# The stage behind attention 2: ring pieces in its last group, one list for shared expert and experts, and indirect DMA for the chosen rows

## The chip, the cores and the metric

The kernel runs on one core of a Trainium2 chip. The metric is the device time of one execution in microseconds (us). TensorE (PE) multiplies matrices, VectorE (DVE) and ScalarE (ACT) work on vectors, GpSimd (POOL) does further vector work and issues some DMAs, SyncE (SP) issues the others. Every engine works through its own queue in order and waits on semaphores for the others.

## The reference

2048 tokens of 256 features (E) go through one gated layer with two attentions and a mixture of experts, and a second one with an attention and a dense network. Cut to what the change touches:

```python
def xattn(x, ctx):                                   # layer 0
    a = layernorm(x + relu(attend(x, x, x, masked) @ Wo1 + bo1)) * g1 + b1           # attention 1
    c = relu(attend(ctx, ctx, a) @ Wo2 + bo2)                                        # attention 2
    c = layernorm(c + c) * g2 + b2
    f = relu(c @ Wf + bf)
    return layernorm(c + f) * g3 + b3
def moe(h):                                          # h: normalised x
    shared = layernorm(silu(h @ sw1.T + sb1) * (h @ sw2.T + sb2)) @ sw3.T + sb3
    rows = h[index_b, index_t]                       # 512 chosen rows
    top = argmax(sigmoid(rows @ eg_w.T + eg_b) + exp_bias)                           # one of 8 experts
    weights = softmax([sigmoid(rows @ sg_w.T + sg_b), score[top]])
    expert = expert_mlp[top](rows)                   # as shared, with weights of its own
    shared[index_b, index_t] = shared[index] * weights[0] + expert * weights[1]
    return shared
x = x + tanh(g_xattn[0]) * xattn(layernorm(x), ctx)
x = x + tanh(g_ffn[0]) * moe(layernorm(x))
x = x + tanh(g_xattn[1]) * (attend(layernorm(x), ctx) @ Wo + bo)                     # attention 3
x = x + tanh(g_ffn[1]) * dense_network(layernorm(x))
```

Attention has 16 heads of 16 features; the context has 1601 tokens.

## The kernel before

**Tiling.** The tokens are four chunks (`NC`) of 512, each of four row tiles (`R`) of 128. The 16 heads are four groups (`NG`). A unit (a, g, qc) of attention is one group of heads and one chunk of queries; run 1 has the 32 units of attentions 1 and 2 (0 to 15, 16 to 31), run 2 the 16 of attention 3.

**Order in attention.** `Plan` writes one order by hand for all engines. A unit needs the row maxima of its scores first: PE computes raw scores tile by tile into a ring of three PSUM banks (4, 5, 6), DVE reduces each bank to a maximum (`row_max`), and these tiles are spread over the steps of the units ahead of their own. When a unit has all of its maxima, PE transposes them (`turn_max`), DVE splits them into three bf16 parts (`split_max`), and SP stores them and loads them back as rows of the queries (`scr_m`). Then come the unit's own scores, ACT's exponentials and PE's product with the values, step by step. `where[step]` lists which further pieces stand behind a step. In attention 1's last group such pieces are there already: B1 (`B1_o`, `B1_wo`, `B1_norm`, `B1_x`, `B1_q`) is the output projection, normalisation and next queries, chunk by chunk, each through a bank of the ring.

**Behind attention 2.** All of attention 2 ends first (`normed_1`). Then:
- DVE makes the one-hot map `which` (L1536, 16 compares of 128 x 512).
- A loop of two trips, with two chunks ("lanes") in each, does B2 (the product with `wo2`, relu, normalisation, the product with `wf`, normalisation, update of x, normalisation) and the shared expert (`sw12`, silu, normalisation, `sw3`). PE's products are L944 with the bias L947, its transposes L919, the shared expert's last product L1163 with L1165. ACT moves the transposes to SBUF and does relu and silu, POOL does reciprocal roots (`rs`, L665) and copies (L695, L736), DVE statistics and scalings.
- The chosen rows are gathered by 64 products with `which` (L1172); gate; experts' products (L1188, L1216), of which DVE selects each row's expert with a one-hot column (`picked`, L1613).
- POOL and DVE make a second map `where_to` (L741), and 128 products (L1228, in halves) bring the results back to their tokens.
- A loop of two trips makes the queries of attention 3 (Q3), and SP stores them in three bf16 parts.
- SP loads keys, values and queries of attention 3's first group (L517, L520, L527), each behind all of Q3. Attention 3 begins with a head: 52 tiles of its first unit and 14 of the second, then the maximum's trip, then scores.

The experts' weights are loaded by SP behind `normed_1`.

## Time and profile before

| | us |
|---|---|
| median of 3 runs | 2651.78 |
| the runs | 2646.77 to 2655.57 |
| the profiled execution | 2640.62 |
| its span | 2638.6 |
| attention 2's units 29, 30, 31 in it | 38.3, 34.5, 27.1 |
| last value of attention 2 to first maximum of attention 3 stored | 508.4 |

Durations of single instructions and stretches come from the profiled execution. A fp32 product of PE stands in the trace as two records, so that x4 there are two instructions. A window's row gives its length, the busy time of each engine (with the count of records), the clock that PE was granted as a share of 2.4 GHz, and the share and rate of DMA.

### The profile page before, as it was taken

What the parts mean: (1) busy time and instruction counts of PE and PEld (TensorE: products, weight loads), DVE (VectorE), ACT (ScalarE), POOL (GpSimd) and SP (SyncE); (2) the same over time, 40 slices, a digit from 0 to 9 for tenths busy, and PEclk for the clock granted to TensorE, in tenths of its full rate; (3) what the DMA queues carried; (4) which work ended last, traced back from release to release, by engine and by line L of the source; (5) the groups of instructions that cost most, each with busy time, mean ns of one, the idle gap of its engine ahead of it and who ended that gap; (6) DMA issues with size and microseconds to landing.
All of it is one profiled execution on the core that took longest, in us unless ns stands there. A gap on an engine that the chain in (4) does not pass through costs nothing.

```text
span 2638.6 us, 34314 instructions
## 1 busy us (share of the span) xinstructions
PE 2332.1 (88%) x12290; PEld 924.0 (35%) x12290; DVE 1822.1 (69%) x3506; ACT 1202.6 (46%) x1297; POOL 166.6 (6%) x117
## 2 busy tenths in 40 slices
PE   5679999998999999999995759773999999999898
PEld 3433333333333333333333434350233333332455
DVE  6379888887778888888825241544898899886122
ACT  2224555554346666666651111010566666667211
POOL 2320000001110000000001011012000000000000
PEclk8879999999899999999986668785899999999899
DMA  7844040420032040400010000005400404000100
GB/s 224 216 156 57 2 66 13 55 41 19 19 59 43 2 65 2 59 8 2 1 49 0 0 0 0 0 24 88 65 2 1 66 2 65 1 2 2 36 16 16
DMA packets 83873, 101.96 MB, mean 39 GB/s; under 512 B 10875, under 2 KB 67586, under 8 KB 83338
## 3 DMA queue, kind: packets, MB, share of 16 engines
q1 hardware_dynamic: 83722, 99.89, 19.2%
q8 instruction: 102, 1.67, 0.3%
q14 instruction: 49, 0.40, 0.1%
HBM read 65.72 MB, written 34.14 MB: 38 GB/s over the span
## 4 chain that ended last, share of the span: by engine, by line
PE 75%; DVE 14%; issue 5%; DMA 2%; ACT 1%; SPq 1%; POOL 1%; DVEq 0%; POOLq 0%; ACTq 0%
PE ps L1056 20%; PE ps L1036 18%; PE ps L1122 16%; DVE mxb L1421 6%; PE ps L1252 3%; PE ps L944 2%; PE ps L1261 2%; PE ps L947 1%; PE ps L1228 1%; PE ps L1172 1%; PE ps L969 1%; PE ps L1066 1%; PE ps L977 1%; DMA scr_v<-arena 1%; SPq L527 1%
## 5 line engine op out<-in xcount | busy, mean ns | idle before, releaser
L1421 DVE TENSOR_REDUCE mxb<-ps 128x1 f32<-128x512 f32 (+4 forms) x2304 | 1353.4, 646 | 176.2 <-PE ps L1036 154.9
L832 ACT ACTIVATE arena<-ps 128x1024 f32<-128x1024 f32 (+4 forms) x1152 | 1077.4, 985 | 783.4 <-PE ps L1122 646.7
L1036 PE MATMUL ps<-arena 96*128 96x512 bf16 (+2 forms) x2688 | 781.7, 347 | 102.0 <-DVE mxb L1421 45.9
L1122 PE MATMUL ps<-arena 99*128 99x512 bf16 (+3 forms) x2304 | 663.4, 372 | 0.6
L1056 PE MATMUL ps<-arena 128*32 128x512 f32 (+4 forms) x4608 | 596.7, 590 | 1.2 <-ACT arena L832 1.2
L1036 PEld LDWEIGHTS ps<-arena 96*128 96x128 bf16 x2688 | 216.1, 98 | 722.9 <-issue 613.4
L1122 PEld LDWEIGHTS ps<-arena 99*128 99x128 bf16 (+1 forms) x2304 | 216.4, 99 | 229.8 <-ACT arena L832 34.8
L1056 PEld LDWEIGHTS ps<-arena 128*32 128x32 f32 (+1 forms) x4608 | 90.7, 108 | 192.2 <-issue 171.2
L919 PE MATMUL ps<-identf,hb 128*128 128x128 f32 x112 | 23.8, 383 | 87.5 <-DVE hb L1299 67.6
L773 ACT ACTIVATE xT<-ps 128x1024 f32<-128x1024 f32 x14 | 14.3, 1025 | 174.8 <-PE ps L919 174.8
L665 POOL TENSOR_TENSOR rs<-ve,mhalf 128x4 f32<-128x4 f32 x33 | 34.9, 1058 | 919.9 <-DVE ve L1484 488.6
L1252 PE MATMUL ps<-xT,arena 128*128 128x512 f32 x192 | 86.2, 610 | 1.2 <-ACT xT L773 1.2
L695 POOL COPY hb<-o_sb 128x1024 f32 x4 | 4.6, 1161 | 1217.3 <-DVE rec L1528 1213.2
L1449 DVE COPY accS<-ps 128x512 f32<-128x512 f32 x48 | 33.0, 688 | 63.1 <-PE ps L1056 61.8
L1689 DVE TENSOR_TENSOR arena<-arena,ps 128x512 f32<-128x512 f32 x24 | 16.5, 689 | 61.5 <-ACT arena L896 61.5
L1039 PE MATMUL ps<-mask_qk,identb 128*128 128x128 bf16 x256 | 59.0, 232 | 0.0
L1252 PEld LDWEIGHTS ps<-xT,arena 128*128 128x128 f32 x192 | 37.5, 196 | 47.7 <-issue 46.8
L1333 DVE CAST arena<-arena 128x1024 bf16<-128x1024 f32 x20 | 13.9, 693 | 57.1 <-ACT arena L787 22.5
L919 PEld LDWEIGHTS ps<-identf,hb 128*128 128x128 f32 x112 | 19.4, 200 | 94.3 <-DVE hb L1299 43.0
L674 POOL TENSOR_TENSOR arena<-arena 128x1024 bf16<-128x1024 f32 x20 | 44.6, 2248 | 102.6 <-ACT arena L796 102.6
L1126 PE MATMUL ps<-mask_kq,identb 128*128 128x128 bf16 x256 | 49.7, 222 | 0.0
L1261 PE MATMUL ps<-arena 128*128 128x256 f32 x192 | 42.5, 381 | 3.6 <-DVE arena L1689 3.6
(235 smaller groups left out, 1559.4 us busy)
## 6 DMA issues: line engine op xcount, KB each, us to landing
arena<-scr_k SPq DMA_DIRECT2D x72, 256.0 KB, 8.7
arena<-scr_q SPq DMA_DIRECT2D x66, 256.0 KB, 12.9
scr_v<-arena SPq DMA_DIRECT2D x12, 1024.0 KB, 6.2
arena<-scr_v SPq DMA_DIRECT2D x12, 1024.0 KB, 16.4
scr_k<-arena SPq DMA_DIRECT2D x36, 256.0 KB, 3.1
scr_q<-arena SPq DMA_DIRECT2D x36, 256.0 KB, 2.4
scr_m<-mparts SPq DMA_DIRECT2D x144, 4.0 KB, 1.4
x_sb<-in_x SPq DMA_DIRECT2D x4, 512.0 KB, 6.6
```

What stands on the lines that cost most here:

```text
L674: pool.tensor_tensor(parts[w][2], pr[w], parts[w][1], ALU.subtract).then_inc(part_lo, 1)
L832: act.activation(probs[2 * (s % 2) + pair][0:kn, :, c0:CH], ps[0:kn, 2 * pair:2 * pair + 2, c0:CH], ACT.Exp, scale=scales[plan.units[u][0] ...
L919: last = pe.transpose(ps[:, bank + cc, r * P:(r + 1) * P], src[:, r, cc * P:(cc + 1) * P], identf[:, :])
L944: last = pe.matmul(dst, xt[:, cc, r * P:(r + 1) * P], w[:, cc, :], start=(cc == 0), stop=(cc == 1 and bias is None))
L1036: mm = pe.matmul(ps[:, b, at:at + n], sq[0:QROWS, j, q0:q0 + P], sk[0:QROWS, j, kb * CH:kb * CH + n], start=True, stop=not masked)
L1039: mm = pe.matmul(ps[:, b, n - P:n], identb[:, :], mask_qk[:, :], start=False, stop=True)
L1056: mm = pe.matmul(ps[32 * j:32 * j + 32, ACC, c0:CH], vg[g % 2][0:kn, kt, j, :], probs[2 * (s % 2) + j // 2][0:kn, j % 2, c0:CH], start=(kt ...
L1122: mm = pe.matmul(ps[0:kn, j, c0:CH], sk[0:QROWS + 3, j, kt * P:kt * P + kn], sq[0:QROWS + 3, j, qc * CH + c0:qc * CH + CH], start=True, st ...
L1126: mm = pe.matmul(ps[:, j, c0:c0 + P], identb[:, :], mask_kq[:, :], start=False, stop=True)
L1252: mm = pe.matmul(ps[:, b + u, :], wgu[:, u, cc, f * P:(f + 1) * P], xT[:, cc, :], start=(cc == 0), stop=(cc == 1))
L1261: mm = pe.matmul(ps[:, 6 + r // 2, (r % 2) * E:(r % 2) * E + E], hT[:, f, r * P:(r + 1) * P], wd[:, f, :], start=(f == 0), stop=(f == FF / ...
L1421: dve.tensor_reduce(dst, ps[:, b, 0:nj * n].rearrange("p (j n) -> p j n", j=nj), AX.X, ALU.max).then_inc(ring_free, 1)
```

## The change

1. In `Plan`, B2 of chunks 0 to 2 becomes ring pieces in attention 2's last group (units 29, 30, 31): two halves each of `B2_o`, `B2_wo`, `B2_norm1`, `B2_h`, `B2_wf`, `B2_norm2`, `B2_norm3` at steps 2 to 11 of a unit. DVE moves all of their banks (before, ACT moved transposes and did the relus).
2. The rest, up to and with Q3, is one straight list `MOE` for all engines, over a ring of all eight banks (`RING_M`), in place of two loops and a straight part: B2 of chunk 3 between pieces of the shared expert, then the experts (each of 16 up and 16 down pieces in its own bank, `EU` and `ED`), then Q3 with one chunk at a time.
3. SP stores h (the normalised x), x, and the shared expert's result chunk by chunk. POOL gathers the chosen rows of h (`G_h`), x (`G_x`) and the shared result (`G_s`) by four indirect DMAs each, and scatters the finished rows of x by four (`E_out`). SP then loads all of x back. The maps `which`, `tok_id` and `where_to` and their products are gone; the indices for the DMAs are made in five small DVE operations in the first pass.
4. The experts' weights are loaded within attention 2's last group, and so are keys and values of attention 3's first group; its queries are stored and loaded chunk by chunk (`move_q`). PE goes on from attention 2 without `normed_1`, and from the list to attention 3 when both counts of `RING_M` are full.

```diff
+            base = -10
+            for c in range(NC - 1):
+                base = max(self.start[8 * NG - NC + c + 1] + 2, base + 10)
+                for at, piece in ((0, "B2_o"), (1, "B2_wo"), (3, "B2_norm1"), (4, "B2_h"), (5, "B2_wf"),
+                                  (7, "B2_norm2"), (9, "B2_norm3")):
+                    self.where[base + at][2].extend([(piece, c, 0), (piece, c, 1)])
+                self.sp.append((base + 9.5, "h2", c))
...
+        if run == 1:
+            free = self.start[7 * NG] + 1.5
+            turns = sorted(t for t in self.turned.values() if t >= free)
+            self.sp += [(turns[0] + 0.3, "moe", None), (turns[1] + 0.3, "kv", (3, 0))]
...
+MOE = (both("SH_t", 0) + both("B2_o", 3) + both("SH_up", 0) + both("B2_wo", 3) + both("SH_t", 1) + [("SH_norm", 0)]
+       + both("B2_norm1", 3) + [("SH_h", 0)] + both("B2_h", 3) + both("SH_up", 1) + both("B2_wf", 3)
+       + both("SH_dn", 0) + [("SH_norm", 1)] + both("B2_norm2", 3) + [("SH_h", 1)] + both("SH_t", 2)
+       + both("B2_norm3", 3) + both("SH_up", 2) + both("SH_dn", 1) + [("G_h",), ("SH_norm", 2), ("SH_h", 2)]
+       + both("SH_t", 3) + [("G_x",)] + both("XG_t") + [("GATE",)] + both("SH_up", 3) + both("SH_dn", 2) + [("OH_t",)]
+       + [("EB", r) for r in range(R)] + [("GATE2",)] + four("EU", 0) + [("SH_norm", 3)] + four("EU", 1)
+       + [("E_mul", 0), ("SH_h", 3)] + four("EU", 2) + [("E_mul", 1)] + both("SH_dn", 3) + [("G_s",)] + four("EU", 3)
+       + [("E_mul", 2), ("E_mul", 3), ("E_norm",), ("E_h",)] + four("ED", 0) + [("E_sw",)]
+       + [i for r in range(1, R) for i in four("ED", r) + [("E_out", r - 1)]] + [("E_out", R - 1)]
+       + [("Q3_stats", 0), ("Q3_norm", 0)] + both("Q3_x", 0)
+       + [i for c in range(1, NC) for i in [("Q3_stats", c)] + both("Q3_q", c - 1) + [("Q3_norm", c)] + both("Q3_x", c)]
+       + both("Q3_q", NC - 1))
...
+RING_M = Ring("M", [i for i in MOE if i[0] not in MOE_NO_ENTRY],
+              ("SH_t", "B2_o", "B2_h", "SH_h", "SH_dn", "XG_t", "OH_t", "EB", "E_h", "Q3_x"), tuple(range(8)))
...
+            def store_h2(c):
+
+                sp.wait_ge(sem("h2_B2"), START + 2 * c + 2)
+                if c > 0:
+                    sp.wait_ge(sem("h2_out"), START + 16 * c)
+                    sp.wait_ge(sem("x_out"), START + 16 * c)
+                sp.dma_start(rows_of(scr_h, c), o_sb[:, R * c:R * c + R, :]).then_inc(sem("h2_out"), 16)
+                sp.dma_start(rows_of(scr_x, c), x_sb[:, R * c:R * c + R, :]).then_inc(sem("x_out"), 16)
...
+            def store_shared(c):
+
+                empty(sp, RING_M, ("SH_dn", c, 1))
+                sp.wait_ge(sem("x_up"), START + 2 * c + 2)
+                if c > 0:
+                    sp.wait_ge(sem("s_out"), START + 16 * c)
+                    sp.wait_ge(sem("y_out"), START + 16 * c)
+                sp.dma_start(rows_of(scr_s, c), shr[c % 2]).then_inc(sem("s_out"), 16)
+                sp.dma_start(rows_of(scr_y, c), x_sb[:, R * c:R * c + R, :]).then_inc(sem("y_out"), 16)
...
-            ew_in = sem("ew_in")
-            sp.dma_start(ew12, A["ew12"].rearrange("(c p) n -> p c n", p=P)).then_inc(ew_in, 16)
-            sp.dma_start(ew3, A["ew3"]).then_inc(ew_in, 16)
             sp.dma_start(eb[0:NE, :], A["eb"]).then_inc(ew_in, 16)
-            with sp.Fori(0, NC // 2) as c:
-                for u in range(2):
-                    store_parts("Q3", c, u, "q3", c * 2 + u)
-            for w in range(2):
-                sp.wait_ge(parts_out[w], START + 48 * (2 * NC + 2))
-            load_kv(3, 0)
-            load_q(3, 0)
...
+            for item in MOE:
+                if item == ("B2_norm3", 3, 1):
+                    store_h2(3)
+                elif item[0] == "SH_dn" and item[2] == 1:
+                    store_shared(item[1])
+            sp.wait_ge(sem("y_fix"), 16 * R)
+            for c in range(NC):
+                sp.dma_start(x_sb[:, R * c:R * c + R, :], rows_of(scr_y, c)).then_inc(sem(f"x_back_{c}"), 16)
+            for c in range(NC):
+                move_q(3, c, q3_parts[c % 2])
...
+            def gather(dst, scr, done):
+
+                for r in range(R):
+                    pool.indirect_dma_start(dst[:, r, :], None, scr, bass.IndirectOffsetOnAxis(ap=gather_at[:, r:r + 1], axis=0))\
+                        .then_inc(sem(done), 16)
+
+            def scatter(r):
+                if r == 0:
+                    pool.wait_ge(sem("y_out"), START + 16 * NC)
+                pool.wait_ge(sem("rows_new"), START + r + 1)
+                pool.indirect_dma_start(scr_y, bass.IndirectOffsetOnAxis(ap=scatter_at[:, r:r + 1], axis=0),
+                                        rows_x[:, r, :], None, bounds_check=S - 1, oob_is_err=False)\
+                    .then_inc(sem("y_fix"), 16)
...
+            pool.wait_ge(sem("index_made"), START + 2)
+            for item in MOE:
+                if item[0] == "G_h":
+                    pool.wait_ge(sem("h2_out"), START + 16 * NC)
+                    gather(rows_h, scr_h, "xg_in")
+                elif item[0] == "G_x":
+                    pool.wait_ge(sem("x_out"), START + 16 * NC)
+                    gather(rows_x, scr_x, "xr_in")
+                elif item[0] == "G_s":
+                    pool.wait_ge(sem("s_out"), START + 16 * NC)
+                    gather(rows_s, scr_s, "sg_in")
...
+                elif item[0] == "E_out":
+                    scatter(item[1])
+                elif item[0] == "Q3_q" and item[2] == 1:
+                    split_q3(item[1])
+                else:
+                    ask_rstd(item)
...
+            def b2_wo(ring, c, half):
+                empty(pe, ring, ("B2_o", c, 1))
+                two_tiles(ring, ("B2_wo", c, half), xT, wt["wo2"], bias_row["bo2"], half)
+
+            def b2_h(ring, c, cc):
+                pe.wait_ge(sem("hb_B2"), START + 2 * c + 2)
+                turn_rows(ring, ("B2_h", c, cc), hb, cc)
+
+            def b2_wf(ring, c, half):
+                empty(pe, ring, ("B2_h", c, 1))
+                two_tiles(ring, ("B2_wf", c, half), xT, wt["wf"], bias_row["bf"], half)
...
-            pe.wait_ge(sem("kept"), START + NC)
-            pe.wait_ge(sem("gather_map"), START + 1)
-            for half in range(2):
-                for t in range(S // P):
-                    mm = pe.matmul(ps[:, half, :], o_sb[:, t, half * P:(half + 1) * P], which[:, t, :],
-                                   start=(t == 0), stop=(t == S // P - 1))
-            mm.then_inc(sem("mm_MOE"), 1)
...
+            def xg_t(ring, cc):
+                pe.wait_ge(sem("xg_in"), 16 * R)
+                turn_rows(ring, ("XG_t", cc), rows_h, cc)
...
+            def expert_down(ring, r, n):
+                if (r, n) == (0, 0):
+                    empty(pe, ring, ("E_h",))
+                b = enter(ring, ("ED", r, n))
+                pe.matmul(ps[:, b, :], xT[:, 0, r * P:(r + 1) * P], ew3[:, n * 512:(n + 1) * 512], start=True,
+                          stop=True).then_inc(sem("ring_full_M"), 1)
...
+            pe.wait_ge(sem("exp_1"), START + 2 * len(PLANS[1].steps))
+            for piece, *which in MOE:
+                if piece in pieces:
+                    pieces[piece](RING_M, *which)
...
+            attend(2, ((sem("ring_free_M"), RING_M.total["vector"]), (sem("ring_act_M"), RING_M.total["scalar"])))
...
+            def new_rows(ring, r):
+                link(dve.scalar_tensor_tensor(out=vals[:, r, :], in0=vals[:, r, :], scalar=small[:, 4, r:r + 1],
+                                              in1=rows_s[:, r, :], op0=ALU.mult, op1=ALU.add))
+                dve.scalar_tensor_tensor(out=rows_x[:, r, :], in0=vals[:, r, :], scalar=tg[:, 2:3], in1=rows_x[:, r, :],
+                                         op0=ALU.mult, op1=ALU.add).then_inc(sem("rows_new"), 1)
+
+            def stats_x3(ring, c):
+                dve.wait_ge(sem(f"x_back_{c}"), START + 16)
+                xc = x_sb[:, R * c:R * c + R, :]
+                stats(xc, 0, 1e-5)
+                stats(xc, 1, 1e-5)
```

`two_tiles` is the product of two row tiles with its bias (L1180, L1181 after), `turn_rows` four transposes (L1170), `stats` and `scale_shift` are the two halves of a normalisation.

Three places of the orders, before and after. First DVE at the maximum of attention 2's unit 30; before, with tiles of the next unit (`mxb`) around the split (`mneg`, `mparts`):

```order
L1428 TENSOR_REDUCE mx<-mxb 128x16
L1421 TENSOR_REDUCE mxb<-ps 128x1 x2
L1436 TENSOR_SCALAR mneg<-ps 16x128
L1438 CAST mparts<-mneg 16x128
L1439 TENSOR_TENSOR mres<-mneg,mparts 16x128
L1440 CAST mparts<-mres 16x128
L1441 TENSOR_TENSOR mparts<-mres,mparts 16x128
L1421 TENSOR_REDUCE mxb<-ps 128x1 x10
```

After, from the same reduction `mx`; `z` and `x_sb` are B2's second normalisation and update of x of a chunk:

```order
L1693 TENSOR_REDUCE mx<-mxb 128x16
L1600 SCALAR_TENSOR_TENSOR z<-z,mv,row_g 128x256 x2
L1604 SCALAR_TENSOR_TENSOR z<-z,rs,row_b 128x256 x2
L1661 SCALAR_TENSOR_TENSOR x_sb<-z,tg,x_sb 128x512
L1589 BN_STATS st<-x_sb 128x6 x2
L1592 BN_AGGR mv<-st 128x2 x2
...
L1595 TENSOR_SCALAR ve<-mv 128x4
L1701 TENSOR_SCALAR mneg<-ps 16x128
L1703 CAST mparts<-mneg 16x128
```

The pieces of `B2_norm2` (both halves; the left-out rows are the second half) now stand between the maximum and its split.

PE from the gather to the end of the scatter; `arena` is the shared scratch memory, here the maps and the experts' weights:

```order
L1172 MATMUL ps<-arena,o_sb 128x512 x32
L1180 MATMUL ps<-gate_w,xT 128x9 x8
L1188 MATMUL ps<-arena,xT 128x512 x8
L1195 MATMUL ps<-identf,oh 8x128 x4
L1199 MATMUL ps<-arena,ohT 128x512 x4
L1188 MATMUL ps<-arena,xT 128x512 x24
L1209 MATMUL ps<-identf,z 128x128 x4
L1216 MATMUL ps<-arena,z 128x512 x16
L1228 MATMUL ps<-arena 128x257 x64
```

After, from the gathered rows' transposes (the second row is the shared expert's chunk 3, the third the gathered rows) to the last product of the experts:

```order
L1326 MATMUL ps<-identf,arena 128x128 x4
L1170 MATMUL ps<-identf,o_sb 128x128 x8
L1170 MATMUL ps<-identf,arena 128x128 x8
L1342 MATMUL ps<-gate_w,accS 128x9 x8
...
L1350 MATMUL ps<-identf,oh 8x128 x4
L1358 MATMUL ps<-arena,ohT 128x512 x4
L1363 MATMUL ps<-arena,accS 128x512 x16
L1326 MATMUL ps<-identf,arena 128x128 x4
L1363 MATMUL ps<-arena,accS 128x512 x8
...
L1371 MATMUL ps<-identf,arena 128x128 x4
L1378 MATMUL ps<-arena,xT 128x512 x16
```

The products L1172 and L1228 are gone, and pieces of the shared expert stand between those of the experts.

POOL behind attention 2; before (rows of a loop's body left out):

```order
L736 COPY o_sb<-hb 128x1024
L736 COPY o_sb<-arena 128x1024
L664 REGISTER_ALU
L665 TENSOR_TENSOR rs<-ve,mhalf 128x4
...
L741 IOTA arena 128x8192
L665 TENSOR_TENSOR rs<-ve,mhalf 128x4
...
L753 MEMSET arena 3x8192 x2
```

After:

```order
L790 TENSOR_TENSOR rs<-ve,mhalf 128x4 x15
L860 DMA arena<-scr_h,gather_at 128x256 x4
L860 DMA arena<-scr_x,gather_at 128x256 x4
L790 TENSOR_TENSOR rs<-ve,mhalf 128x4
L860 DMA arena<-scr_s,gather_at 128x256 x4
L790 TENSOR_TENSOR rs<-ve,mhalf 128x4
L867 DMA scr_y<-arena,scatter_at 2048x256 x4
L790 TENSOR_TENSOR rs<-ve,mhalf 128x4 x2
L875 TENSOR_TENSOR arena<-arena 128x1024
```

The copies, the iota and the refilled rows of ones are gone; sixteen indirect DMAs stand in the same queue as the reciprocal roots `rs`.

## Rows read from the trace of the kernel before

**Rows 1.** The page: busy time, and the granted clock in 40 slices.
```profile
PE 2332.1 (88%) x12290; PEld 924.0 (35%) x12290; DVE 1822.1 (69%) x3506; ACT 1202.6 (46%) x1297; POOL 166.6 (6%) x117
...
PEclk8879999999899999999986668785899999999899
```

**Rows 2.** Windows: attention 2's units 29, 30, 31 (columns in the first row).
```profile
core 0: us, PE busy (x) PEld busy (x) DVE busy (x) ACT busy (x) POOL busy (x), PEclk, DMA share, GB/s
1255.00:1293.30 38.30, 37.58 (x226) 11.98 (x226) 34.37 (x61) 25.20 (x27) 0.00 (x0) 1.00 0.01 2
1293.30:1327.80 34.50, 34.30 (x205) 9.72 (x204) 23.48 (x44) 24.87 (x27) 0.00 (x0) 1.00 0.01 2
1327.80:1354.90 27.10, 26.10 (x156) 5.27 (x154) 1.40 (x4) 23.64 (x25) 0.00 (x0) 1.00 0.00 1
```

**Rows 3.** Windows: the stage behind attention 2, to attention 3's first scores.
```profile
1354.90:1480.00 125.10, 82.40 (x234) 47.97 (x234) 54.52 (x142) 16.11 (x17) 15.60 (x14) 0.65 0.07 26
1480.00:1603.40 123.40, 85.43 (x235) 48.94 (x235) 44.34 (x122) 17.14 (x18) 10.81 (x10) 0.62 0.00 0
1603.40:1633.30 29.90, 29.84 (x65) 12.87 (x64) 0.00 (x0) 1.04 (x2) 0.00 (x0) 0.93 0.00 1
1633.30:1709.10 75.80, 53.79 (x128) 23.70 (x128) 43.28 (x99) 7.75 (x11) 7.98 (x2) 0.85 0.00 0
1709.10:1742.80 33.70, 30.13 (x128) 25.75 (x128) 12.42 (x24) 0.00 (x0) 0.00 (x0) 0.93 0.00 1
1742.80:1790.00 47.20, 22.78 (x64) 13.37 (x64) 20.70 (x60) 14.45 (x17) 15.04 (x9) 0.73 0.18 59
1790.00:1822.20 32.20, 0.03 (x1) 0.06 (x1) 0.00 (x0) 0.00 (x0) 12.86 (x2) 0.50 0.96 141
1822.20:1863.30 41.10, 37.28 (x85) 8.20 (x86) 39.73 (x72) 0.00 (x0) 0.00 (x0) 0.50 0.09 13
```

**Rows 4.** Timeline of PE in the first loop (start, duration, operation): transposes, row tiles.
```profile
1403.13 1.13 PE L944 MATMUL ps<-wf,xT 128*128 128x256 f32 x4
...
1404.82 1.13 PE L944 MATMUL ps<-wf,xT 128*128 128x256 f32 x4
...
1435.98 1.97 PE L919 MATMUL ps<-identf,hb 128*128 128x128 f32 x8 [20.99 <-DVE hb L1299]
```

**Rows 5.** Groups by line and form: DVE, attention 1's last group (count, busy, mean ns).
```profile
L1465 DVE COPY xT<-ps 128x512 f32<-128x512 f32 x16 | 11.1, 692 | 8.4 <-PE ps L1074 8.0
L1489 DVE SCALAR_TENSOR_TENSOR z<-z,mv,row_g 128x256 f32<-128x256 f32 x16 | 7.0, 475 | 0.0
L1478 DVE BATCH_NORM_STATS2 st<-z 128x6 f32<-128x256 f32 x16 | 6.0, 418 | 0.3
L1481 DVE BATCH_NORM_AGGREGATE mv<-st 128x2 f32<-128x6 f32 x16 | 2.0, 166 | 0.3
```

**Rows 6.** Windows: units without B1 pieces, with them, and the unit behind.
```profile
456.60:563.20 106.60, 102.42 (x711) 39.28 (x712) 88.52 (x175) 62.47 (x73) 0.00 (x0) 1.00 0.31 41
573.50:795.80 222.30, 200.28 (x1063) 78.44 (x1064) 160.76 (x315) 88.36 (x99) 30.22 (x24) 0.94 0.22 42
795.80:834.20 38.40, 37.75 (x226) 11.69 (x225) 34.21 (x63) 25.17 (x26) 1.08 (x1) 1.00 0.41 65
```

**Rows 7.** Timeline of DVE in the experts: the selects of one row tile.
```profile
1650.15 4.12 DVE L1613 SCALAR_TENSOR_TENSOR arena<-ps,oh,arena 128x256 f32<-128x256 f32 x8 [4.87 <-issue]
```

**Rows 8.** The page: DMA issues (count, size of one, us to landing).
```profile
scr_m<-mparts SPq DMA_DIRECT2D x144, 4.0 KB, 1.4
x_sb<-in_x SPq DMA_DIRECT2D x4, 512.0 KB, 6.6
```

**Rows 9.** Timeline of POOL: copies in the first loop, the iota of `where_to`.
```profile
1357.71 1.32 POOL L695 COPY hb<-o_sb 128x1024 f32 x1 [560.84 <-DVE rec L1528]
...
1463.67 1.04 POOL L695 COPY arena<-o_sb 128x1024 f32 x1 [1.95 <-PE ps L1157]
...
1633.32 6.97 POOL L741 IOTA arena<- 128x8192 f32 x1 [52.96 <-PE ps L1172]
```

**Rows 10.** Timeline of SP's queue: the store of a maximum.
```profile
1855.17 1.25 SPq L538 DMA_DIRECT2D scr_m<-mparts  x3
```

More of the change, by code:

```diff
@@ L227, with both, four @@
 PLANS = {run: Plan(run) for run in RUNS}
+def both(piece, *c):
+    return [(piece, *c, half) for half in range(2)]
+def four(piece, r):
+    return [(piece, r, n) for n in range(4)]
+MOE = (both("SH_t", 0) + both("B2_o", 3) + both("SH_up", 0) + both("B2_wo", 3) + both("SH_t", 1) + [("SH_norm", 0)]
[10 more added lines that the diff above has]
+       + both("Q3_q", NC - 1))
@@ new lines, in two_tiles @@
+            def two_tiles(ring, item, xt, w, bias, half):
+                b = enter(ring, item)
+                n = w.shape[1]
+                for r in range(2):
+                    dst, at = ps[:, b, r * E:(r + 1) * E], (2 * half + r) * P
+                    for cc in range(n):
+                        pe.matmul(dst, xt[:, cc, at:at + P], w[:, cc, :], start=(cc == 0), stop=False)
+                    mm = pe.matmul(dst, ones[:, :], bias, start=False, stop=True)
+                mm.then_inc(sem(f"ring_full_{ring.name}"), 1)
@@ L1513, in do @@
                 def do(items):
                     for piece, *which in items:
-                        pieces[piece](*which)
+                        pieces[piece](ring, *which)
                 do(plan.head)
@@ L1629, in _ @@
                         link(ins)
[L1630 to L1645 removed]
+                ins.then_inc(freed(ring), 1)
```

945 lines of the change are left out of this document (493 added, 452 removed).

## The prediction

> **What bounds the kernel now.** I read the busy times and slices first, then windows over the units of attention 2, over the stage behind it and over the last group of attention 1, then timelines inside them. The page shows TensorE busy 88% of the span and VectorE 69%; the clock row falls from 9 and 10 tenths to 6 to 8 in one place [rows 1]. That place is the stage between the last unit of attention 2 and the first maximum of attention 3. In attention, PE sets the pace: unit 29 takes 38.3 us with PE busy 37.58 and DVE 34.37; units 30 and 31, which have fewer tiles of later units to compute, take 34.5 and 27.1 with DVE busy 23.48 and 1.40 [rows 2]. So DVE has room in the last two units and almost none in unit 29.
>
> The stage is 508.4 us long, the sum of its eight windows [rows 3]: two trips of the loop (125.1, 123.4), the gather by matmul (29.9), experts (75.8), scatter by matmul (33.7), Q3 (47.2), a wait for loads (32.2) and the head of attention 3 (41.1). PE is busy 341.7 us of it, much of that at a granted clock of 0.62 to 0.73. No engine is full: PE waits for a normalisation, DVE for PE, POOL for both.
>
> **What the change moves, and its price.**
>
> *Units of work.* At 2.4 GHz eight transposes take 1.97 us, and one row tile of a product (two halves of K and a bias) starts every 1.69, as two neighbouring starts show [rows 4]. A chunk of B2 is 2 x 1.97 + 2 x 4 x 1.69 = 17.4 us of PE. A chunk of the shared expert is 1.97 + 6.7 + half of 1.97 + some 4.7 (a row tile with one half of K) = 14.4. On DVE a chunk of B2 is 4 copies and 4 evictions of 0.69, 16 scalings of 0.475, 12 statistics of 0.418 with their aggregates (together 7.1), two updates of x and four narrow ops of the last normalisation (1.4 each time, an estimate from the same rows): 23 us [rows 5].
>
> *B2 of chunks 0 to 2 inside attention 2's last group.* They enter units 29 to 31. If the work of each engine only added up, the units would take the longer of PE and DVE: 37.6 + 17.4 = 55.0 against 34.4 + 23 = 57.4; 34.3 + 17.4 = 51.7 against 46.5; 26.1 + 17.4 = 43.5 against 24.4. Sum 152.6, against 99.9 before: +52.7, the low end. Pieces of this kind already stand in attention 1's last group: there 222.3 us go by where the same units without them are the 106.6 and 38.4 around, so the four chunks cost 77.3 for 222.3 − 145.0, with PE busy 60.1 more [rows 6]. That is 1.29 us per us of PE, hence 3 x 17.4 x 1.29 = 67. One thing is worse here: on DVE the second normalisation stands ahead of the maximum's split in units 30 and 31, 7.5 us of work (8 scalings 3.8, 4 statistics with aggregates 2.3, 2 updates 1.4 [rows 5]). Behind the split wait SP (store of the maximum, its load), the first scores of the next unit, and ACT's exponentials. PE has a few steps of values to cover it, so I take 5 of the possible 15. Forecast +72. The high end is the price in the old loop, 125.1 us for two chunks of 31.8 of PE, 1.97: 3 x 17.4 x 1.97 = +103. What covers these pieces is PE work of attention; where they come to a wait of their own in PE's queue, every tile and value behind them waits too.
>
> *The list.* What is left of the two trips is four chunks of the shared expert and one of B2: 4 x 14.4 + 17.4 = 75 us at full clock. In the trips PE was busy 167.8 for 127.2 of work at full clock, 1.32, so 99. Experts keep 53.8 of PE, Q3 22.8 [rows 3]. That is 176 of PE. Waits were 80.7 in the trips, 22.0 in the experts and 24.4 in Q3. In the list there is other work beside most chains, but some ends stay bare. The first transposes, statistics and the chain of B2's last chunk: 20 (a quarter of the 80.7, as one of four chunks of B2 is left). The experts: the chain from the last product of the up half to the hidden units, and the select on DVE that paces the down half (8 selects of 256 columns take 4.12 us [rows 7], 16.5 for 4 row tiles, before PE's next work can start): 19. Gathers 5, scatter and the reload of x 13 (6.6 for a load of 512 KB [rows 8], statistics, reciprocal root, normalisation), Q3 with one lane in place of two 17. Sum 74, list 250. Low end: waits at half, 37, gives 213; high end: waits as before (PE 176 and 116 of the 127.1 of waits), 292. GATE, the one-hot pieces and the per-expert layout of ew12 hold the same products; evictions move from wide reads of four banks to single banks, at the price of more, shorter ones on ACT, which is busy 13 and 14% of the trips [rows 3].
>
> *What goes.* The gather by matmul, 29.9, and the scatter, 33.7, go whole from PE; the DVE and POOL work for the maps (16 compares on DVE behind the last unit, the iota of 6.97 us [rows 9]) goes with them. The wait for loads, 32.2 us with PE idle and DMA at 0.96, goes too: keys and values are asked for one unit ahead of the end, and each chunk of q3 when it is made. The extra loads (experts' weights, keys, values) are queued on SP between stores of maxima; they are issued a whole unit of 38 us before the next maximum, so I cost them at nothing; if that cover is gone, each late microsecond stands in front of one unit's first scores. The head of attention 3, 41.1, stays: its 52 tiles, the maximum's trip and the first scores are the same, and DVE is busy 39.73 us of it, so a higher clock would shorten it little.
>
> *Indirect DMA.* No row of before shows one. Twelve gathers and four scatters of 128 rows are issued by POOL. The low bound is an ordinary store of SP, three issues in 1.25 us [rows 10] and 1.4 us to landing [rows 8]: nothing that the list would not hide. The high bound is POOL's longest instruction of the stage, 6.97 us each [rows 9]: 28 for the four on which the experts' transposes wait, of which about 8 stand beside other pieces, 28 for the four scatters, 20 of them bare, and some 10 by which reciprocal roots of the last shared chunk come late behind gathers on POOL: +50. The work they give POOL is nearest to its copy of 512 KB, four times as much, in 1.04 us [rows 9], to which the 1.4 to landing comes; I take 2 to 2.5 us each, 10 per four, which is what the 5 and the 13 above leave room for.
>
> By the Trainium skill ("DMA: Bandwidth & Descriptors", section "Anatomy of one DMA") a DMA from GpSimd has a fixed cost of about 2.0 us plus its bytes at 436 GB/s: 2.3 us for 128 KB, an estimate, by which the sum would be the same. Against the change speaks the row in which POOL's copy takes 1.32 us beside a busy DVE and 1.04 alone [rows 9], 27% more. The same page (section "SWDGE vs HWDGE vs iDMA") says that GpSimd writes its descriptors into SBUF, from which a VectorE mode locks it out; at 27% on 12 gathers of 2.3 us the sum would be 7 us longer, an estimate. Here no run shows it yet.
>
> **Sum.** After: 72 + 250 + 41 = 363 us against 508.4: −145. The profiled execution took 2640.6 us (span 2638.6); the median of the runs shown, 2651.8, is 11 above it. 2640.6 − 145 = 2495.6, and as a median 2507. Low end 53 + 213 + 41 = 307, −201, about 2450; high end 103 + 292 + 41 = 436, −72, about 2579.
>
> **Rivals.**
> 1. *The list overlaps well.* With bank pieces of four stages in one order the clock stays at 2.4 GHz and waits fall to half: list 213 and last group near 60; −194, about 2458. For it: 0.93 to 1.00 wherever PE has work without gaps [rows 2, 3]. Against it: PE is in order, and every piece behind a chain waits with it.
> 2. *Waits in order win.* The list is one queue per engine; DVE's selects, normalisations and evictions wait for each other, and PE runs much of the time at 1.2 GHz, as in the head and partly in Q3 (0.50, 0.73 [rows 3]). List 292, last group 90 to 103: about 2570.
> 3. *Indirect DMAs cost about 7 us each.* +50: 2557.
> 4. *The change doesn't do what it says*: the loads of q3 or keys still stand ahead of attention 3. 32.2 stays: 2539.
> 5. *Slower than before.* POOL pays so much per indirect DMA that the gain is eaten. Nine to ten of the sixteen stand bare (four gathers of h, one or two of x that hold a reciprocal root, four scatters); 145 / 9.5 = 15 us more than the 2 taken, so it decides from 17 us each. At 20 us each: 9.5 x 18 = 171, that is +26, 2678. The longest POOL row, 6.97 [rows 9], speaks against it.
>
> **Chances.** Forecast 0.55; rival 1 0.15; rival 2 0.17; rival 3 0.08; rival 4 0.02; rival 5 0.03. The range 2450 to 2578 holds the forecast, the ends of its bounds and rivals 1 to 4 nearly whole; some 0.15 lies outside. A measurement of this kernel can tell about 0.3%, 8 us, from no change: all cases but rival 5 are faster by more. Faster 0.96, within 0.01, slower 0.03.
>
> **What would show it.** In the profile after: units 29, 30 and 31 of about 62, 58 and 52 us; about 250 from the last value of attention 2 to the first tile of attention 3; no load in front of that tile; four gathers in under 10 us on POOL; PE's bare waits before the transposes of the gathered rows, before the experts' hidden units and between x coming back and Q3. Wrong would be: units of attention 2 that wait for a maximum by more than 10 us, a list whose PE clock is under 0.65, gathers of 7 us or more.

## The result, and the profile after

| | before | after |
|---|---|---|
| median | 2652.4 us (4 runs) | 2500.4 us (4 runs) |
| all runs | 2646.8 to 2655.6 | 2499.8 to 2504.2 |
| profiled execution | 2640.6 | 2504.2 |
| units 29, 30, 31 | 38.3, 34.5, 27.1 | 72.4, 62.7, 44.8 |
| from there to attention 3's first scores | 508.4 | 299.6 |

The ratio is 0.9432, with a 95% interval from 0.9417 to 0.9446: 152 us less. The forecast was 2507. Between the two profiled executions lie only 136 us: before, the median is 11.8 us above the profiled execution, after, 3.8 us below it. So a comparison of two single executions has some 10 us of play.

The page after, busy time and clock:

```profile
PE 2274.8 (91%) x12106; PEld 879.4 (35%) x12106; DVE 1823.8 (73%) x3556; ACT 1186.7 (47%) x1298; POOL 149.6 (6%) x121
...
PEclk8879999999999999999989855866999999999899
```

PE is busy 57 us less than in [rows 1], and the clock row still has its hole. The windows that answer to [rows 2, 3]: units 29 to 31, then the list in four stretches (to the experts' first product, to their last up product, to Q3's first transposes, to its end), then the head of attention 3:

```profile
core 0: us, PE busy (x) PEld busy (x) DVE busy (x) ACT busy (x) POOL busy (x), PEclk, DMA share, GB/s
1248.50:1320.90 72.40, 59.73 (x290) 22.86 (x291) 54.99 (x118) 25.29 (x27) 3.02 (x3) 0.88 0.17 34
1320.90:1383.60 62.70, 52.15 (x269) 19.39 (x270) 43.80 (x101) 25.31 (x27) 3.02 (x3) 0.96 0.23 56
1383.60:1428.40 44.80, 43.46 (x220) 15.91 (x220) 21.90 (x57) 23.26 (x24) 3.02 (x3) 0.94 0.00 1
...
1428.40:1554.50 126.10, 108.33 (x288) 61.45 (x284) 44.72 (x146) 21.20 (x36) 14.99 (x15) 0.59 0.14 42
1554.50:1605.70 51.20, 44.24 (x92) 18.80 (x93) 25.04 (x67) 8.17 (x15) 4.91 (x5) 0.83 0.17 52
1605.70:1643.50 37.80, 16.64 (x37) 7.37 (x37) 23.75 (x58) 0.60 (x1) 5.03 (x5) 0.73 0.19 63
1643.50:1686.00 42.50, 29.25 (x67) 13.76 (x67) 21.72 (x56) 8.20 (x12) 9.41 (x6) 0.74 0.27 86
...
1686.00:1728.00 42.00, 36.90 (x88) 8.33 (x87) 40.41 (x73) 2.02 (x3) 2.12 (x1) 0.54 0.20 43
```

The group is 179.9 us long in place of 99.9, the list 257.6 (its four windows), the head 42.0. PE is busy 198.5 us of the list, and in the first half of it at 0.59 of its clock. A closer window of that half says more than the mean, PE busy without a gap and at the lower level, 1.2 GHz, for 30 us:

```profile
1460.00:1490.00 30.00, 30.00 (x57) 15.18 (x56) 6.79 (x23) 1.36 (x3) 2.01 (x2) 0.50 0.00 0
```

PE's waits in its timeline after (the wait stands in brackets): for the split of unit 30's maximum, for unit 31's maximum to come back, for x to come back ahead of Q3, and ahead of attention 3's first tile:

```profile
1306.05 0.58 PE L1245 MATMUL ps<-arena 96*128 96x512 bf16 x1 [6.26 <-DVE mneg L1701]
...
1379.83 1.89 PE L1298 MATMUL ps<-arena 99*128 99x512 bf16 x4 [5.74 <-DMA arena<-scr_m]
...
1643.47 1.97 PE L1170 MATMUL ps<-identf,hb 128*128 128x128 f32 x8 [20.46 <-DVE hb L1864]
...
1685.56 0.82 PE L1245 MATMUL ps<-arena 96*128 96x512 bf16 x3 [1.64 <-DVE arena L1878]
```

No load stands in front of the first tile. The indirect DMAs in POOL's timeline (a gather of h, one of the shared result), and in the view of DMA issues (us from issue to landing):

```profile
1516.31 0.95 POOL L860 DMA_INDIRECT arena<-scr_h,gather_at  x1 [0.30 <-issue]
...
1597.36 0.95 POOL L860 DMA_INDIRECT arena<-scr_s,gather_at  x1 [0.30 <-issue]
```

```profile
arena<-scr_h,gather_at POOLq DMA_INDIRECT x4, 3.3
arena<-scr_x,gather_at POOLq DMA_INDIRECT x4, 4.5
arena<-scr_s,gather_at POOLq DMA_INDIRECT x4, 3.2
scr_y<-arena,scatter_at POOLq DMA_INDIRECT x4, 2.3
```

### The profile page after: what moved, and what is told of

It is laid out like the page before. It is cut to its first block, busy times and chain, and to the rows that moved or that the text cites. A ratio compares the mean times of both kernels' runs of the same rounds, so it can differ in the third digit from the quotient of the medians.

```text
span 2502.1 us, 33769 instructions
## 1 busy us (share of the span) xinstructions
PE 2274.8 (91%) x12106; PEld 879.4 (35%) x12106; DVE 1823.8 (73%) x3556; ACT 1186.7 (47%) x1298; POOL 149.6 (6%) x121
## 3 DMA queue, kind: packets, MB, share of 16 engines
q8 instruction: 103, 1.69, 0.3%
## 4 chain that ended last, share of the span: by engine, by line
PE 77%; DVE 16%; issue 3%; DMA 1%; ACT 1%; SPq 1%; POOL 1%; POOLq 0%; DVEq 0%; ACTq 0%
PE ps L1265 21%; PE ps L1245 18%; PE ps L1298 16%; DVE mxb L1686 7%; PE ps L1180 4%; PE ps L1412 3%; PE ps L1181 3%; PE ps L1421 2%; PE ps L1187 2%; PE ps L1363 1%; PE ps L1170 1%; PE ps L1275 1%; PE ps L1128 1%; PE ps L1136 1%; DMA scr_v<-arena 1%
## 5 line engine op out<-in xcount | busy, mean ns | idle before, releaser
L1170 PE MATMUL ps<-identf,hb 128*128 128x128 f32 x96 | 18.4, 343 | 32.0 <-DVE hb L1864 29.2
L1055 ACT ACTIVATE arena<-ps 128x512 f32<-128x512 f32 x24 | 14.3, 597 | 66.6 <-PE ps L1412 66.6
L980 ACT ACTIVATE arena<-ps 128x512 f32<-128x512 f32 x16 | 9.6, 597 | 71.6 <-PE ps L1181 47.3
L1136 PE MATMUL ps<-wv,accS 128*128 128x256 f32 x72 | 20.9, 450 | 23.8 <-DVE arena L1506 23.5
L1187 PE MATMUL ps<-xT,wq 128*128 128x512 f32 x64 | 38.6, 748 | 2.8 <-ACT xT L980 2.8
```

The lines of the kernel that those rows point to most:

```text
L1187: mm = pe.matmul(ps[:, b, :], w[:, cc, oc * P:(oc + 1) * P], xt[:, cc, :], start=(cc == 0), stop=(cc == 1))
```

## The experiments

All are edits of the changed kernel but one. Theory, throughout: the gain is the sum of four things: B2 done beside attention, no products for gather and scatter, no load ahead of attention 3, and cheap indirect DMAs. The first three are undone one at a time, for the fourth the gathers are doubled. What limits the rest is DVE's long pieces in the last group and PE's clock in the list.

**B2 back in the list** (`b2_in_list`).

```diff
-            for c in range(NC - 1):
+            for c in range(0):
...
+MOE = ([i for n in ("B2_o", "B2_wo", "B2_norm1", "B2_h", "B2_wf", "B2_norm2", "B2_norm3") for i in both(n, 0)]
+       + [i for c in range(1, NC) for i in (
+           both("SH_t", c - 1) + both("B2_o", c) + both("SH_up", c - 1) + both("B2_wo", c) + [("SH_norm", c - 1)]
+           + both("B2_norm1", c) + [("SH_h", c - 1)] + both("B2_h", c) + both("SH_dn", c - 1) + both("B2_wf", c)
+           + both("B2_norm2", c) + both("B2_norm3", c))]
```

> Part 1 undone alone: B2 of chunks 0 to 2 stands in the list (woven with the shared expert of the chunk before) and not in attention 2's last group. By the prediction's prices the group falls from 180 us to 100 (80 less) and the list grows by 3 x 17.4 us of PE at the old loop's 1.97, 103: about 2523 (2510 to 2545). Rival: the list takes the pieces into its waits at 1.32 or less, 69: 2489 or less, and the place inside attention brought nothing.

Measured: 2561.8 us (2557.1 to 2565.1), 61 more than the changed kernel. Its list in one window:

```profile
1352.40:1741.50 389.10, 255.43 (x670) 138.17 (x671) 171.15 (x480) 45.34 (x76) 43.44 (x40) 0.67 0.13 41
```

The list is 131.5 us longer: PE is busy 57 more, and waits 134 in place of 59. For the prediction's 52.2 us of PE work that is a price of 2.5, above the 1.97 of the old loop, and the group gave back 80. So the place beside attention is worth 61 us, outside the expected 10 to 45: the list gained 75 us of waits with the pieces, where no work of attention stands beside them. Part of the 2.5 belongs to this order of the pieces, which was not varied.

**Keys and values late** (`kv_late`).

```diff
-            self.sp += [(turns[0] + 0.3, "moe", None), (turns[1] + 0.3, "kv", (3, 0))]
+            self.sp += [(turns[0] + 0.3, "moe", None)]
...
                 move_q(3, c, q3_parts[c % 2])
+            load_kv(3, 0)
```

> Keys and values of attention 3's first group are loaded behind the last chunk of Q3, as in the kernel before; all else as in the changed kernel. By the prediction most of the 32 us wait comes back: 18 to 28 us more, 2518 to 2528, PE idle in front of the first tile. Rival: the load lies on no path, or its bytes slow the last units of attention 2 where it stands now: 2495 to 2502.

Measured: 2527.5 us (2525.5 to 2535.3), 27 more. PE's timeline at attention 3's first tile:

```profile
1706.08 6.23 PE L1246 MATMUL ps<-arena 96*128 96x512 bf16 x11 [27.99 <-DMA arena<-scr_v]
```

The wait is back with the values as its end. In units 29 to 31 (70.4, 64.2, 45.2) nothing is gained without the load, so it costs nothing where the change put it.

**Products put back** (`products`).

```diff
+                    b = enter(ring, ("XG_t", 0))
+                    for half in range(2):
+                        for t in range(S // P):
+                            pe.matmul(ps[:, b, :], o_sb[:, t, half * P:(half + 1) * P], code[:, 0:M], start=(t == 0),
+                                      stop=(t == S // P - 1))
...
+                    pe.wait_ge(sem("rows_new"), START + R)
+                    for t in range(S // P):
+                        for m in range(R):
+                            pe.matmul(ps[:, b, 0:E + 1], code[:, m * P:(m + 1) * P], code[:, 0:E + 1], start=(m == 0),
+                                      stop=(m == R - 1))
```

> The 32 products of the old gather and the 64 of the old scatter are put back on PE, on other data and with results that nothing uses, the first ahead of the gathered rows' transposes, the second behind the finished rows and ahead of Q3's first transposes; the indirect DMAs stay. By the prediction the products stood whole on the path: the first cost about 30 us, the second 34 less the 20 us that PE waits there anyway for x to come back: +44 in all, about 2544 (2535 to 2555). Rival: the list's waits and a higher clock behind the long products take them in: 2520 or less.

Measured: 2544.5 us (2543.8 to 2546.8), 44 more. The second set in PE's timeline, and the list's window:

```profile
1658.28 29.98 PE L1393 MATMUL ps<-code 128*128 128x257 f32 x128 [8.56 <-DVE arena L1863]
```

```profile
1435.40:1727.40 292.00, 244.72 (x671) 133.64 (x671) 115.19 (x326) 38.16 (x64) 34.45 (x31) 0.77 0.15 48
```

The wait of 20.5 us ahead of Q3 became 8.6 of wait and 30.0 of products, 18 more where 14 was expected. With 29 of the first set that makes 47, but the list as a whole grew by 34 in this execution. Of the 13 between them, 8 went ahead of the first set, in pieces that are the same in both kernels: some of them ran at the upper level of the clock here. Behind the sets only 4 to 5 came back, most of it in Q3. The products stood on the path; that the medians differ by just the 44 expected is in part chance.

**Gathers twice** (`gathers_twice`).

```diff
+                if done != "xg_in":
+                    pool.wait_ge(sem("spare_in"), 16 * R if done == "xr_in" else 32 * R)
+                for r in range(R):
+                    pool.indirect_dma_start(spare[:, r, :], None, scr, bass.IndirectOffsetOnAxis(ap=gather_at[:, r:r + 1], axis=0))\
+                        .then_inc(sem("spare_in"), 16)
```

> Each of the three gathers is issued a second time, into a spare tile that nothing reads: twelve indirect DMAs more on POOL, with a wait between the repeats. In the trace of the changed kernel one takes POOL 1.25 us and lands 3.3 us after issue, so the rows of h and x cost nothing more (PE has other work), and those of the shared result hold the experts' reciprocal root by 5 to 8 us: 2503 to 2509. By the rival in which an indirect DMA is dear on the path (7 us each): 25 us or more, from 2525.

Measured: 2506.0 us (2503.8 to 2509.0), 5.6 more for twelve DMAs. That is within what executions of the changed kernel differ by (`after_again` below, 2494.1 to 2506.4), and the list took 254.7 us in this trace, between its 251.0 and 257.6 without the repeats. At 7 us each and bare, 25 or more would have come; rival 3 and rival 5, dear indirect DMAs, fall. Scatters were not repeated.

**The second normalisation behind the split** (`norm2_behind`).

```diff
-                                  (7, "B2_norm2"), (9, "B2_norm3")):
+                                  (8, "B2_norm2"), (9, "B2_norm3")):
```

> B2_norm2 stands one step later, behind the maximum's split on DVE, all else as in the changed kernel (2500 us, profiled 2504). By the prediction's step on the split: in the changed kernel PE waits 6.3 us for the split of unit 30's maximum and 5.7 us for unit 31's maximum to come back; both go, 8 to 12 us less: 2488 to 2493. Rival: the sum of work on DVE and PE sets these units, the wait moves to another piece: 2498 to 2502.

Measured: 2498.3 us (2491.8 to 2504.2), not to be told from 2500.4. Units 29 to 31, and one wait of PE:

```profile
1257.60:1328.60 71.00, 59.53 (x290) 23.01 (x291) 54.70 (x119) 25.41 (x27) 3.02 (x3) 0.90 0.29 52
1328.60:1385.40 56.80, 51.99 (x269) 20.08 (x269) 42.31 (x94) 24.70 (x26) 2.01 (x2) 0.97 0.07 22
1385.40:1433.60 48.20, 44.22 (x224) 15.90 (x220) 23.66 (x65) 23.74 (x25) 4.03 (x4) 0.93 0.07 23
```

```profile
1318.23 1.18 PE L1245 MATMUL ps<-arena 96*128 96x512 bf16 x2 [5.70 <-DVE mxb L1686]
```

The wait for the split is gone, and 5.7 us stand a few steps later, for a ring bank that DVE has not emptied: the same 7.5 us of normalisation in one piece, with tiles behind it. Unit 30 gains 5.9, unit 31 loses 3.4, and the group is 176.0 us long in place of 179.9: a gain of 4 for two waits of 12. The rival holds for the most part: what costs is less the place of the piece than its length in front of a ring of three banks.

**Bias products over the full height of the array** (`bias_full`). In the changed kernel each row tile ends in a product of one row of ones with one row of bias; here a matrix with ones in row 0 and zeros below meets the whole weight matrix in whose row 0 the bias lies.

```diff
+        ones_f = sb("ones_f", [P, P])
...
-                    mm = pe.matmul(dst, ones[:, :], bias, start=False, stop=True)
+                    mm = pe.matmul(dst, ones_f[:, :], bias, start=False, stop=True)
...
-                two_tiles(ring, ("B2_wf", c, half), xT, wt["wf"], bias_row["bf"], half)
+                two_tiles(ring, ("B2_wf", c, half), xT, wt["wf"], bias_all["bf"], half)
```

> The bias products of the ring pieces (B1, B2, shared expert) run over all 128 rows of the array (ones in row 0, zeros below, against a full weight matrix whose row 0 is the bias) in place of over one row; result and count of columns are the same. In the changed kernel PE is busy without a gap from 1460 to 1490 us of the trace and still gets 0.50 of its clock. If what PE does in these products holds the clock down, it rises in the list from 0.68 to 0.85 or more, PE's 198 us of work there fall to about 150, and the time by 30 to 50 us: 2450 to 2470. Rival: the waits ahead of the pieces set the clock; it stays near 0.68 and the time at 2498 to 2502.

Measured: 2448.3 us (2446.4 to 2450.6), 52 less than the changed kernel; against before 0.9234 (0.9219 to 0.9250). The list's window:

```profile
1419.30:1631.50 212.20, 148.80 (x479) 93.80 (x479) 115.26 (x326) 37.99 (x64) 34.32 (x31) 0.82 0.21 66
```

The clock is 0.82 in place of 0.68, PE's work 149 in place of 198, the list 45 us shorter, with nearly the same waits (63 and 59). Against all three traces that hold this list unchanged (257.6, 251.0 and 241.9, see `after_again`) it is 30 to 45 shorter. PE's timeline shows two effects. First two neighbouring row tiles of the changed kernel at full clock, the first with its bias (L1181), and two in the stretch at 0.50:

```profile
1435.41 1.13 PE L1180 MATMUL ps<-sw,z 128*128 128x256 f32 x4
1436.47 0.69 PE L1181 MATMUL ps<-wk,ones 1*128 1x256 f32 x2
1437.10 1.13 PE L1180 MATMUL ps<-sw,z 128*128 128x256 f32 x4
...
1463.13 2.08 PE L1180 MATMUL ps<-sw,z 128*128 128x256 f32 x4
...
1466.28 2.08 PE L1180 MATMUL ps<-sw,z 128*128 128x256 f32 x4
```

and two with full-height bias, in the same place of the list, behind the same waits:

```profile
1442.03 1.97 PE L1176 MATMUL ps<-identf,hb 128*128 128x128 f32 x8 [2.70 <-DVE hb L1610]
...
1447.87 1.03 PE L1186 MATMUL ps<-sw,z 128*128 128x256 f32 x4
1448.73 0.59 PE L1187 MATMUL ps<-wk,ones_f 128*128 128x256 f32 x2
1449.17 1.03 PE L1186 MATMUL ps<-sw,z 128*128 128x256 f32 x4
```

A row tile takes 1.69 us at the upper level and 3.15 at the lower with one-row bias, 1.30 with full height: the one-row products cost 0.39 even at 2.4 GHz. And the clock, which falls behind the waits in both, is back at the upper level 6 us later here, where the changed kernel stays at or near the lower level up to the experts' long products (0.52 from 1451.8 to 1554.5 us). The one-row products do not by themselves bring the clock down here: from 1433.8 to 1447.8 PE does nothing but row tiles and transposes at 1.00. Nor do they always keep it down: in the kernel before, PE resumed at 1398.5 at 0.50 and ran at 0.97 from 1402.0 on, among the same products, after a gapless stretch at 0.50 from 1365.4 to 1387.5. For the 40 row tiles of the list the first effect is some 16 us, an estimate from the 0.39; the rest of PE's 50 is put down to the clock. PE now comes to the gathered rows sooner, and waits 3.4 us for them there; the gathers of h took 5.0 us from issue to landing in this trace.

**The same in the kernel before** (`before_bias`); the diff is the same edit of `ones` and `bias_row`, and reaches attention 3's output product too.

> The kernel before, with its bias products over all 128 rows of the array in place of one. Its two trips ran at 0.65 and 0.62 of the clock, PE busy 168 us for 127 of work at full clock. If the one-row products hold the clock down there as in the list, it rises to 0.8 or more and up to 40 us go: 2610 to 2630 against 2651. Rival: in the old loop the gaps (PE idle a third of each trip) set the clock: 2645 to 2653.

Measured: 2571.1 us (2565.2 to 2573.8) against 2649.1, 78 less, about twice the most that was expected. The two trips:

```profile
1345.70:1440.30 94.60, 52.25 (x214) 44.11 (x215) 54.53 (x142) 15.09 (x16) 15.59 (x14) 0.73 0.09 34
1440.30:1540.10 99.80, 60.84 (x256) 51.42 (x255) 44.34 (x122) 18.16 (x19) 10.81 (x10) 0.76 0.00 0
```

They take 194.4 in place of 248.5 [rows 3], 54 of the 78; PE's work falls from 167.8 to 113.1. The expectation counted the clock alone; with 0.39 per row tile, 64 of them are 25 more. The two profiled executions lie 71.6 apart. Of the rest, 9.2 fall ahead of attention 2's first unit, which is reached at 786.5 in place of 795.7 us; attention 1's last group holds such products too, but executions of one code differ by as much there. Some 8 fall behind the trips, where attention 3's output product holds them; in `best` below this edit of that product alone goes with 6.3. With full-height bias in both, the change is worth 2571 − 2448 = 123 us, or some 6 more with attention 3's output product edited in both, and not 152. That the difference comes from fewer of these products standing in a stage at the lower clock is an argument: 64 row tiles in the trips, 40 in the list.

**Halves apart** (`halves_bias`, on top of `bias_full`), and the version for chunks 0 and 1 alone (`best`, with full-height bias in attention 3's output product too).

```diff
-                for at, piece in ((0, "B2_o"), (1, "B2_wo"), (3, "B2_norm1"), (4, "B2_h"), (5, "B2_wf"),
-                                  (7, "B2_norm2"), (9, "B2_norm3")):
-                    self.where[base + at][2].extend([(piece, c, 0), (piece, c, 1)])
+                for at, then, piece in ((0, 0, "B2_o"), (1, 2, "B2_wo"), (3, 4, "B2_norm1"), (5, 5, "B2_h"), (6, 7, "B2_wf"),
+                                        (8, 9, "B2_norm2"), (10, 10, "B2_norm3")):
+                    self.where[base + at][2].append((piece, c, 0))
+                    self.where[base + then][2].append((piece, c, 1))
```

> Full-height bias products as in bias_full (2448), and the two halves of each B2 piece in attention 2's last group stand one step apart where they wait for DVE, the second normalisation behind the maximum's split. If PE's waits there (11 for ring banks and the split, 5.6 for unit 31's maximum) come from DVE's long pieces in front of ring banks, most go: 8 to 14 us less, 2434 to 2440. Rival, as norm2_behind suggests: the sum of DVE and PE work sets the units, the waits only move: 2444 to 2450.

Measured: 2449.9 us (2446.2 to 2451.6), the same as bias_full. In the windows units 29 and 30 do what was expected, 119.9 in place of 132.0, and most of it is given back behind them:

```profile
1247.30:1314.90 67.60, 55.51 (x290) 23.25 (x291) 54.17 (x118) 25.30 (x27) 3.02 (x3) 0.92 0.26 46
1314.90:1367.20 52.30, 47.91 (x269) 20.62 (x270) 41.14 (x93) 24.78 (x27) 2.01 (x2) 1.00 0.12 35
1367.20:1413.10 45.90, 41.18 (x220) 17.32 (x219) 21.32 (x58) 23.77 (x25) 3.02 (x3) 0.93 0.07 24
...
1413.10:1630.50 217.40, 150.01 (x479) 94.86 (x479) 118.21 (x334) 38.09 (x64) 35.33 (x32) 0.80 0.20 65
```

```profile
1419.14 1.09 PE L1282 MATMUL ps<-identf,accS 128*128 128x128 f32 x4 [6.06 <-DVE accS L1721]
```

Unit 31 is 4 us longer and the list 5: its first transposes wait 6.1 us for the last values' copy, which stands behind chunk 2's later pieces on DVE.

> Full-height bias products in the ring pieces and in attention 3's output product, and halves of B2's pieces one step apart for chunks 0 and 1 alone (chunk 2 as in the changed kernel). In halves_bias units 29 and 30 took 119.9 us against 132.0 in bias_full, but unit 31 and the start of the list gave back 10 because chunk 2's last pieces stood in front of the last bank on DVE. If that is all of it, this keeps the 12: 2448 - 12 = 2436, and some 5 from the output product: 2428 to 2438. Rival: the waits only move once more: 2444 to 2450.

Measured: 2437.7 us (2434.8 to 2441.5), ratio to before 0.9197 (0.9185 to 0.9210): the fastest version, 63 us below the changed kernel, at the upper end of what was expected. It is 10.6 below bias_full, not the 17 of the sum, and of the 11.7 between the two profiled executions 6.3 lie behind attention 3's head (767.7 us for 774.0), where the output product is. The halves are worth some 5 us:

```profile
1246.10:1313.80 67.70, 55.60 (x294) 23.34 (x291) 54.26 (x119) 25.37 (x27) 3.02 (x3) 0.92 0.27 45
1313.80:1366.00 52.20, 47.89 (x269) 20.62 (x269) 41.09 (x92) 24.76 (x27) 2.01 (x2) 1.00 0.13 37
1366.00:1412.00 46.00, 41.14 (x220) 17.19 (x219) 24.24 (x67) 23.77 (x25) 4.03 (x4) 0.93 0.07 24
1412.00:1626.00 214.00, 150.58 (x482) 95.90 (x479) 115.24 (x325) 38.10 (x64) 34.31 (x31) 0.81 0.21 65
```

The list is back at 214, but unit 31 still takes 46.0 in place of 41.6: chunk 1's last halves now end in it, and PE waits 3.4 us there for a copy that stands behind them on DVE.

**The changed kernel once more** (`after_again`).

> The changed kernel once more, beside the others on one chip: 2498 to 2504 if single executions differ as before; its stretch up to attention 2, which began between 786 and 798 us in the runs so far with the same code, may lie anywhere in that band.

Measured: 2499.3 us (2494.1 to 2506.4); units 70.4, 64.1, 45.2, and the list

```profile
1428.60:1679.60 251.00, 192.00 (x483) 99.43 (x479) 115.28 (x326) 38.29 (x64) 34.49 (x31) 0.70 0.18 56
```

In this execution the list took 251.0, in the first one 257.6, in norm2_behind, whose list is the same, 241.9 with a clock of 0.73: how soon the clock comes back differs from execution to execution.

## Why the prediction came out as it did

**What was removed.** Right in kind, and shown part by part: undone alone, the place of B2 costs 61, the late load 27, the products 44, together 133 of the 152 us. That the three add up was not tried, nor were the other parts (two loops become one list, x goes through memory, other evictions).

**Load and head.** The wait of 32.2 went, and nothing took its place (1.6 us); late keys and values cost 27, within the 18 to 28 expected. The head stayed at 42.0 for 41.1.

**Indirect DMAs.** The forecast took 2 to 2.5 us each on POOL; a gather takes 1.25 from issue to issue, and four have landed some 8 us after the first began (3 x 1.25 + 0.95 + 3.3, an estimate from these rows). The 5 us of bare wait that the sum held for them are not in this trace: PE goes on to the gathered rows without a wait. By the Trainium skill ("DMA: Bandwidth & Descriptors", "Anatomy of one DMA") the estimate was 2.3 for one. The scatters agree with it, 2.3 to landing; the gathers took 3.2 to 4.5, and the measurement decides. The page's other rule (section "SWDGE vs HWDGE vs iDMA"), that VectorE in one of its modes locks GpSimd out of descriptor writing, is not seen in this trace: the issue takes 0.95 us beside DVE's selects (the row at 1597.36) as at 1516.31, where DVE did little. Whether any of these DVE operations runs in that mode, no run shows.

**The unit of work was misread.** Eight transposes do not take 1.97 us at 2.4 GHz: the row at 1435.98 [rows 4] was granted 0.50, and at a granted 1.00 they take 1.09, as in Q3 after the change:

```profile
1676.69 1.09 PE L1170 MATMUL ps<-identf,hb 128*128 128x128 f32 x8 [2.92 <-DVE hb L1864]
```

The 1.69 of a row tile is at 2.4 GHz. So a chunk of B2 is 15.7 us at full clock and not 17.4, one of the shared expert 13.0 and not 14.4, and the old trips paid 1.46 per us of PE work and not 1.32. The list's 99 stands, as fewer us at a higher price; the last group's forecast would have been +66 in place of +72, farther from what was measured.

**The last group: the term was mis-sized.** +80 where +72 was forecast: PE's work grew by 57 us (155.3 for 98.0) where 52 was counted, the waits by 23 where 20 was. Of the waits, the step was the split of the maximum: 5 us were taken of a possible 15, and the waits were 6.3 and 5.7, 12.0; the others came out smaller, 11 for 15. The units were 72.4, 62.7 and 44.8 where 62, 58 and 52 were named. The prediction had the right piece of DVE work and its 7.5 us, but the reason was half right: with the piece behind the split most of the wait moved to a ring bank, and the median stayed.

**The list: the right total from two terms that were both off.** 257.6 (251.0 in a second execution) for 250. PE's work was put at 176 and was 198.5 (192.0); the waits were put at 74 and were 59. That the sum came so near is luck: one term was 22 too small, the other 15 too large. The step that failed is taking PE's work of each stage at what it had been before. Shared expert and B2, at the price of 1.32 from the old trips, took 108 for 99; the experts 60.4 for 53.8, of which 1.7 are transposes that they did not have before; Q3 29.3 for 22.8. That step treats the lower clock as a share of the work that a denser order would keep or better, and the first half of the list ran at 0.59. The trace of before held a warning: the 22 us in its first trip without a gap and at 0.50 (1365.4 to 1387.5). The waits were smaller in each part: 18 for 25 up to the experts' first product, 28 for 32 in the experts with x's way back, 13 for 17 in Q3. Rival 2 had the half clock right and its cause for the most part wrong: the clock falls behind waits, but with the same waits and full-height bias (`bias_full`) the list has 0.82. The Trainium skill ("TensorE: Matmul & The Clock Gate", section "Part 1: The HAM clock gate") says that the gate follows how busy PE has recently been; here PE was busy without a gap from 1460 to 1490 us and stayed at 1.2 GHz, so a PE that its records show as busy is not by that at the upper level, and the measurement decides.

**The sum.** 80 + 258 + 42 = 380 for 508.4, −129, where −145 was forecast. Another 6.5 us went ahead of attention 2's first unit; seven traces of kernels with the changed kernel's code up to there reach that point between 789 and 798 us, the kernel before at 796, so this need not be an effect of the change. From one profiled execution to the other the change gave 136, 9 less than forecast. That the median, 2500.4, still lies 7 us under the forecast is luck: the 11 us that were added from the profiled execution of before to the median had no counterpart, as after the change the profiled one lay 4 above its median. None of the signs named for being wrong appeared, the nearest being the list's clock, 0.68 where under 0.65 was named.

## What to carry to other kernels

Before a stage is packed more densely, look at the granted clock in windows where PE has no gap: if it is at the lower level there, the shape of the products may hold it, and a denser order need not bring it back. Biases given as products of one row with a row of ones cost 52 us here, and 78 in the kernel before, against the same products over all rows of the array, with zeros. Where work is placed beside a paced loop, look at the longest piece that it puts in front of a small ring of buffers, and at what stands behind it at the end: cut in halves here, it gave 12 us in two units, and most of that was lost again behind them.

## What was not expected of the hardware

One-row products and their neighbours are slower also at 2.4 GHz: 1.69 us for a row tile with them, 1.30 with full-height ones, for the same columns. Of the 0.39, half lies in the two products ahead of the bias (1.06 for 0.86 us from their start to that of the bias), half in the bias (0.63 for 0.43). Behind short waits (2.2 to 4 us) the clock fell to 1.2 GHz in both versions, but with full-height products it was back 5 to 10 us after PE went on, and with one-row products it stayed at or near the lower level for some 100 us in this trace, 30 of them without any gap; in two other traces of the same list its mean clock was 0.70 and 0.73 for 0.68. Twelve indirect DMAs of 128 rows of 1 KB, added to the list, cost 5.6 us, no more than executions of one kernel differ by.
